# Rows of three layers split into fp16 halves in SBUF and turned by DMA instead of by TensorE

## The edit

A tile of layers 1 to 3 is now written twice by ScalarE, once in fp32 (`h32`, two slots that layer 0 uses too) and once in fp16 (`hs_hi`, three slots). GpSimd subtracts the two into `hs_lo`. SyncE issues two DMA transposes for a tile, which write `ht_*_hi` and `ht_*_lo` directly. The TensorE transposes of these layers and the two reads of their banks are gone.

```diff
+            def turn_rows(L, g):                       # SyncE
+                hi, lo, done = (ht_b_hi, ht_b_lo, turned_b) if L == 1 else (ht_a_hi, ht_a_lo, turned_a)
+                for t in range(NT):
+                    n = half_at[L, g, t]
+                    sp.wait_ge(half_lo, n + 1)
+                    if L == 2 and g > 0:
+                        sp.wait_ge(p_done, NPJ * (g - 1) + J_V[3] + t + 1)
+                    for dst, src in ((hi, hs_hi), (lo, hs_lo)):
+                        sp.dma_start_transpose(dst[:, :, t * P:(t + 1) * P], src[:, n % 3, :]).then_inc(done[t], 16)
...
-            for g in range(2, GROUPS):
-                load_rows(g)
-                store_rows(g - 2)
+            turn_rows(2, 0)
+            for g in range(1, GROUPS):
+                if g > 1:
+                    store_rows(g - 2)
+                turn_rows(1, g)
+                turn_rows(3, g - 1)
+                if g + 1 < GROUPS:
+                    load_rows(g + 1)
+                turn_rows(2, g)
...
-            def turn(L, g, t):                         # TensorE; turn1 of layer 1 is the same on h_b
-                dst = w_bank(w_turned(L, g) + t, t)
-                pe.wait_ge(h_ready[L], 4 * g + t + 1)
-                for c in range(NC):
-                    mm = pe.transpose(dst[:, c * P:(c + 1) * P], h_a[:, t % 2, c * P:(c + 1) * P], ident[:, :])
-                mm.then_inc(w_done, 1)
...
             def query(L, g, c):
                 dst = p_bank(g, J_Q[L] + c)
                 if c == 0:
-                    pe.wait_ge(w_lo_s, w_turned(L, g) + NT)
+                    for t in range(NT):
+                        pe.wait_ge(turned_a[t], turned_at(L, g))
...
+            def relu(L, src, g, t):                    # ScalarE
+                n, m = row_at[L, g, t], half_at[L, g, t]
                 act.wait_ge(nbias_ready[L], 4 * g + t + 1)
-                act.activation(h[:, t % 2, :], src[:, t, :], ACT.Relu, bias=nbias[:, L, t:t + 1],
-                               scale=rstd[:, L, t:t + 1]).then_inc(h_ready[L], 1)
+                row_free(n)
+                act.activation(h32[:, n % 2, :], src[:, t, :], ACT.Relu, bias=nbias[:, L, t:t + 1],
+                               scale=rstd[:, L, t:t + 1])
+                if m >= 3:
+                    L3, g3, t3 = halves_order[m - 3]
+                    act.wait_ge((turned_b if L3 == 1 else turned_a)[t3], turned_at(L3, g3))
+                act.activation(hs_hi[:, m % 3, :], src[:, t, :], ACT.Relu, bias=nbias[:, L, t:t + 1],
+                               scale=rstd[:, L, t:t + 1]).then_inc(half_hi, 1)
...
-            def turn_hi(L, g, t):                      # ScalarE
-                act.wait_ge(w_done, w_turned(L, g) + t + 1)
-                act.activation(tile_cols(ht_a_hi, t), chunks(bank_w[t % 2]), ACT.Copy).then_inc(w_hi_s, 1)
-            def turn_lo(L, g, t):                      # VectorE
-                dve.wait_ge(w_hi_s, w_turned_hi(L, g) + t + 1)
-                lo(tile_cols(ht_a_lo, t), chunks(bank_w[t % 2]), tile_cols(ht_a_hi, t), w_lo_s)
+            def rows_lo(L, g, t):                      # GpSimd
+                n, m = row_at[L, g, t], half_at[L, g, t]
+                pool.wait_ge(half_hi, m + 1)
+                pool.tensor_tensor(hs_lo[:, m % 3, :], h32[:, n % 2, :], hs_hi[:, m % 3, :], ALU.subtract)\
+                    .then_inc(half_lo, 1)
```

More of the change, by code:

```diff
@@ L76, in gnn_kernel @@
         work = sb("work", [P, NT, D], F32)
-        h_b = sb("h_b", [P, 2, D], F32)
-        h_a = sb("h_a", [P, 2, D], F32)
+        h32 = sb("h32", [P, 2, D], F32)
+        hs_hi, hs_lo = (sb(f"hs_{s}", [P, 3, D], F16) for s in ("hi", "lo"))
         ht_b_hi, ht_b_lo = (sb(f"ht_b_{s}", [P, NC, ROWS], F16) for s in ("hi", "lo"))
@@ L120, in gnn_kernel @@
         bank_b = [bank("bank_b0"), bank("bank_b1")]
[L123 to L126, removed]
+        NB, NPJ, NW, NS = 22, 28, 16, 8
+        NB_HI, NP_HI, NW_HI = 12, 24, 12
+        J_ADJ, J_PROJ0, J_M1 = 0, 4, 8
+        J_REL, J_SSQ, J_V1, J_OUT1 = 13, 15, (12, 14, 16, 17), 18
         J_Q = {2: 0, 3: 16}
@@ L139, in is_group, with turned_at @@
             return isinstance(g, int) and g == number
[L141 to L145, removed]
         def w_attended(L, g):
[L149 to L155, removed]
-        def w_attended_hi(L, g):
-            return NW_HI * g + (4 if L == 2 else 16 if is_group(g, GROUPS - 1) else 20)
+            return NW * g + (0 if L == 2 else 8)
+        def w_attended_hi(L, g):
+            return NW_HI * g + (0 if L == 2 else 8)
+        rows_order = [(L, g, t) for n in range(GROUPS + 1) for L, g in ((0, n), (1, n), (3, n - 1), (2, n))
+                      if 0 <= g < GROUPS for t in range(NT)]
+        halves_order = [key for key in rows_order if key[0]]
+        row_at = {key: n for n, key in enumerate(rows_order)}
+        half_at = {key: n for n, key in enumerate(halves_order)}
+        def turned_at(L, g):
+            return 32 * (g + 1 if L == 1 else 2 * g + (1 if L == 2 else 2))
         bias0_in, small_in, col_in, adj_in = (sem(n) for n in ("bias0_in", "small_in", "col_in", "adj_in"))
@@ L182, in gnn_kernel @@
         nbias_ready = [sem(f"nbias_ready{i}") for i in range(4)]
-        h_ready = [sem(f"h_ready{i}") for i in range(4)]
+        h0_ready, half_hi, half_lo = sem("h0_ready"), sem("half_hi"), sem("half_lo")
+        turned_b, turned_a = ([sem(f"turned_{n}{t}") for t in range(NT)] for n in "ba")
         xb0_ready = sem("xb0_ready")
@@ L247, in _ @@
                     sp.dma_start(bias0[:, :], b0.partition_broadcast(P)).then_inc(bias0_in, 16)
+                if n == 3:
+                    turn_rows(1, 0)
                 if n == 2:
@@ L255, in _ @@
             load_rows(1)
-            for g in range(2, GROUPS):
-                load_rows(g)
-                store_rows(g - 2)
+            turn_rows(2, 0)
[7 more added lines that the diff above has]
+                turn_rows(2, g)
             store_rows(GROUPS - 2)
+            turn_rows(3, GROUPS - 1)
             store_rows(GROUPS - 1)
@@ L327, in adj0 @@
                 dst = b_bank(g, J_ADJ + t)
-                pe.wait_ge(h_ready[0], 4 * g + t + 1)
+                pe.wait_ge(h0_ready, 4 * g + t + 1)
+                h = h32[:, row_at[0, g, t] % 2, :]
                 for c in range(NC):
-                    mm = pe.matmul(dst[:, c * P:(c + 1) * P], h_b[:, t % 2, c * P:(c + 1) * P], adj_norm_t[:, :],
+                    mm = pe.matmul(dst[:, c * P:(c + 1) * P], h[:, c * P:(c + 1) * P], adj_norm_t[:, :],
                                    start=(c == 0), stop=(c == NC - 1), skip_group_check=True)
@@ L350, in proj0 @@
                 rows_product(dst, "W0", HT_B, t).then_inc(b_done, 1)
-            def turn1(g, t):
-                dst = b_bank(g, J_T1 + t)
-                pe.wait_ge(h_ready[1], 4 * g + t + 1)
-                for c in range(NC):
-                    mm = pe.transpose(dst[:, c * P:(c + 1) * P], h_b[:, t % 2, c * P:(c + 1) * P], ident[:, :])
-                mm.then_inc(b_done, 1)
             def query1(g, c):
@@ L361, in query1 @@
                 if c == 0:
-                    pe.wait_ge(b_lo, NB * g + J_T1 + NT)
+                    for t in range(NT):
+                        pe.wait_ge(turned_b[t], turned_at(1, g))
                 cols_product(dst, "M1", HT_B, c).then_inc(b_done, 1)
@@ L407, in p_bank @@
                 return bank_p[j % 2]
-            def turn(L, g, t):
-                dst = w_bank(w_turned(L, g) + t, t)
-                pe.wait_ge(h_ready[L], 4 * g + t + 1)
-                for c in range(NC):
-                    mm = pe.transpose(dst[:, c * P:(c + 1) * P], h_a[:, t % 2, c * P:(c + 1) * P], ident[:, :])
-                mm.then_inc(w_done, 1)
             def query(L, g, c):
@@ L518, in body @@
                     turn_weights(2, ga, 3)
-                if b:
-                    turn1(gb, 0)
-                if a:
                     project2(ga, 0)
                     attend(2, ga, 2)
-                if b:
-                    turn1(gb, 1)
                 if first:
@@ L532, in body @@
                     multiply_m1(1)
-                if b:
-                    turn1(gb, 2)
                 if a:
                     project2(ga, 2)
-                if b:
-                    turn1(gb, 3)
                 if first:
@@ L547, in body @@
                 if b:
-                    for t in range(3):
+                    for t in range(4):
                         query1(gb, t)
[L550 to L555, removed]
                 if first:
@@ L559, in body @@
                     value1(gb, 0)
-                if a:
-                    turn(3, ga, 2)
-                if b:
                     relation1(gb)
-                if a:
-                    turn(3, ga, 3)
-                if b:
                     value1(gb, 1)
@@ L594, in body @@
                         value(3, ga, t)
[L595 to L598, removed]
```

(105 more changed lines are left out.)

## What the kernel has to compute

```python
for L in range(4):
    h = relu(layernorm(x))                       # 8192 rows of 512, fp32
    if L == 0: x = x + norm_adj @ (h @ W0) + b0
    if L == 1:                                   # q k^T masked by adj.T, rows scaled to norm 1, times v
        rel = adj.T * ((h @ Wq.T) @ (h @ Wk.T).T)
        x = x + (rel / norm(rel, axis=-1)) @ (h @ Wv.T)
    if L == 2:
        o = softmax_attention(h @ w_qkv, adj) @ w_proj + b_proj
        x = x + o + layernorm(o) * gamma + beta
    if L == 3: x = x + softmax_attention(h @ Wq + bq, h @ Wk + bk, h @ Wv + bv, adj)
```

## Baseline

| What | Value |
|---|---|
| time, median of 3 runs (lowest to highest) | 2286.74 us (2286.67 to 2288.59) |
| the profiled execution: its time, its span | 2284.23 us, 2282.4 us |
| TensorE busy | 2201.4 us, 96% of the span |
| VectorE, ScalarE, GpSimd busy | 1661.9, 1018.7, 952.6 us |
| chain that ended last, by engine | TensorE 80%, VectorE 11%, ScalarE 4% |
| DMA, HBM traffic | 20 GB/s over the span |
| granted TensorE clock, mean | 0.989 of full speed |

### Profiler output for the unedited kernel

The page is one execution under the profiler, slowest core; times in us unless marked ns, Lnnn a source line. Parts: engine busy times, 40 slices in busy tenths (PEclk is TensorE's granted clock), DMA queues, the critical chain, the costliest instruction groups (busy, mean ns, idle before and its releaser), DMA issues.

```text
span 2282.4 us, 42015 instructions
## 1 busy us (share of the span) xinstructions
PE 2201.4 (96%) x16753; PEld 1226.9 (54%) x16753; DVE 1661.9 (73%) x2827; ACT 1018.7 (45%) x1649; POOL 952.6 (42%) x1438
## 2 busy tenths in 40 slices
PE   7899999999999999999999999999999999999967
PEld 4455555555555555555555555555555555555534
DVE  4686777877677776777877687776777867677775
ACT  3544444444354534444444354534444444354433
POOL 4253444435354353444435354353434435354341
PEclk9899999999999999999999999999999999999988
DMA  5200000000000100000000000100001000000000
GB/s 171 93 1 19 20 11 29 1 29 11 19 20 1 38 2 19 20 10 29 2 28 11 20 20 1 38 1 19 20 6 33 1 24 15 19 20 1 19 1 19
DMA packets 26370, 49.13 MB, mean 22 GB/s; under 512 B 3520, under 2 KB 3520, under 8 KB 26176
## 3 DMA queue, kind: packets, MB, share of 16 engines
q1 hardware_dynamic: 26176, 46.45, 6.2%
HBM read 29.66 MB, written 16.78 MB: 20 GB/s over the span
## 4 chain that ended last, share of the span: by engine, by line
PE 80%; DVE 11%; ACT 4%; issue 2%; POOL 1%; DMA 0%; DVEq 0%; ACTq 0%; POOLq 0%; SPq 0%
PE bank_p L272 48%; PE bank_b L272 15%; DVE pt_lo L1091 4%; PE bank_s L440 4%; PE bank_b L330 2%; PE bank_w L448 2%; PE bank_b L374 2%; ACT pt_hi L730 2%; PE bank_w L461 2%; PE bank_b L356 1%; DVE bn L957 1%; PE bank_w L464 1%; DVE work L1112 1%; DVE x_late L1116 1%; PE bank_w L413 1%
## 5 line engine op out<-in xcount | busy, mean ns | idle before, releaser
L1349 POOL TENSOR_SCALAR var_eps<-mean_var 128x1 f32<-128x1 f32 x320 | 78.1, 244 | 805.9 <-DVE mean_var L960 802.7
L1367 POOL TENSOR_TENSOR work<-work,row_max 128x512 f32<-128x512 f32 x128 | 133.5, 1043 | 192.8 <-DVE row_max L1078 191.6
L1091 DVE SCALAR_TENSOR_TENSOR pt_lo<-bank_w,pt_hi 64x512 f16<-64x512 f32 x256 | 176.3, 689 | 40.5 <-ACT pt_hi L730 36.7
L1352 POOL TENSOR_TENSOR rstd<-var_eps,neg_half 128x1 f32<-128x1 f32 x320 | 190.3, 595 | 26.6
L272 PE MATMUL bank_p<-ht_a_hi,Q_hi 128*128 128x512 f16 x512 | 195.8, 382 | 3.6 <-DVE ht_a_lo L971 3.0
L1046 DVE SCALAR_TENSOR_TENSOR q_lo<-bank_p,bias_q,q_hi 64x512 f16<-64x512 f32 x128 | 95.5, 746 | 138.4 <-ACT q_hi L702 137.5
L272 PE MATMUL bank_p<-ht_a_hi,K_hi 128*128 128x512 f16 x512 | 194.2, 379 | 1.4 <-DVE q_lo L1049 1.0
L272 PE MATMUL bank_p<-ht_a_lo,Q_hi 128*128 128x512 f16 x512 | 195.6, 382 | 0.0
L272 PE MATMUL bank_p<-ht_a_hi,Q_lo 128*128 128x512 f16 x512 | 195.5, 382 | 0.0
L272 PE MATMUL bank_p<-V_hi,ht_a_hi 128*128 128x512 f16 x512 | 194.1, 379 | 0.0
L272 PE MATMUL bank_p<-ht_a_lo,K_hi 128*128 128x512 f16 x512 | 194.0, 379 | 0.0
(11 more groups left out here) (171 smaller groups left out, 6003.4 us busy)
## 6 DMA issues: line engine op xcount, KB each, us to landing
x_in<-in_x_dram SPq DMA_DIRECT2D x64, 256.0 KB, 2.6
out_dram<-x_late SPq DMA_DIRECT2D x64, 256.0 KB, 2.0
x_mid<-in_L_gnn_weight_dram SPq DMA_DIRECT2D x1, 1024.0 KB, 6.9
x_late<-in_L_gnn_Wq_dram SPq DMA_DIRECT2D x1, 1024.0 KB, 10.4
work<-in_L_gnn_Wk_dram SPq DMA_DIRECT2D x1, 1024.0 KB, 12.6
x_mid<-in_L_gnn_Wv_dram SPq DMA_DIRECT2D x1, 1024.0 KB, 10.6
x_late<-in_L_gnn_w_qkv_dram SPq DMA_DIRECT2D x1, 1024.0 KB, 5.0
work<-in_L_gnn_w_qkv_dram SPq DMA_DIRECT2D x1, 1024.0 KB, 7.3
```

Of the source, the lines that this page charges most:

```text
L1091: sub = dve.scalar_tensor_tensor(out=pt_lo[k, t % 2, :, k], scalar=PS, in1=pt_hi[k, t % 2, :, k], in0=bank_w[J_PT[t] % 2][k, :].rearrange( ...
L1352: pool.tensor_tensor(rstd[:, L, t:t + 1], var_eps[:, L, t:t + 1], neg_half[:, :], ALU.pow)\
L1367: pool.tensor_tensor(heads, heads, row_max[:, t, :].unsqueeze(2).broadcast_to((P, H, N)), ALU.subtract).then_inc(sub_ready[L], 1)
```

## Timing with the edit

Slower: a run takes 4.8% more time than it did.

The changed kernel takes 2398.39 us (median of 4 runs, 2397.4 to 2399.09) against 2287.57 us before: the ratio is 1.0484, 95% interval 1.0466 to 1.0502, so 111 us are lost, about 5%. The profiled execution has a span of 2397.3 us, 114.9 us more than before.

What follows compares the result with a forecast made beforehand. The prediction took TensorE, busy 96% of the span, as the bound. Per group, 0.6 us lost in layer 2, 2.2 lost in layer 3 and 0.8 gained in layer 1 made 2.0 lost, 30 us over 15 groups: 2315 us, range 2225 to 2440.

Steps and rivals of the forecast that it cites:

- What the change takes from TensorE: Turning rows of layers 1 to 3: 192 tiles no longer pass TensorE, 0.44 us each, 84 us in all.
- The transposes' time: Two DMA transposes of 128 KB for each tile: an estimated 4.8 us until both have landed.
- Layer 3: Query after the last shift, ready at 1136.1: passes and subtraction 3.2 us, then 4.8 us; it starts 2.2 us later.
- Layer 2: Query after the last tile's write: 1.5 us later by the transposes, less 0.9 us for two turns; 0.6 us lost.
- Layer 1: Its query has slack before it and keeps about 0.8 us of its gain in a group.
- The slack that was assumed: Spare time before layer 1's query, by which that layer keeps about 0.8 us of its gain.
- the prediction's own sum: Per group: 0.6 us lost in layer 2, 2.2 us in layer 3, 0.8 us gained in layer 1; 2.0 us lost.

## Afterwards

### Why the prediction had the direction right and the size wrong

The prediction was 2315 us, 28 us slower; 2398 us was measured, 111 us slower, inside a range that was wide (2225 to 2440 us). The main cause of what the forecast missed is that layer 3's rows come later, through GpSimd's subtractions between the shifts (a shift is the row offset that ScalarE needs before it can write a tile). From layer 1's query to layer 3's a group loses 5.0 us, 70 us in the 14 full groups. With the subtraction of layer 3 alone cut to 8 of 512 columns this stretch was 3.0 us shorter and 44 of the 111 us came back; with all subtractions cut so, 70; with layer 3 turned by TensorE again, 60. The landing of the transposes is the second cause. With the low halves' transposes left out 56 us came back, none of it in this stretch: it came from layer 2's wait, from a lower TensorE clock behind that wait (22 us when that alone was removed), and from the two ends of the kernel. These effects overlap, so their prices do not add up to 111. Which of the two causes is larger in all is not shown, since half of the transposes stayed in that run.

- **What the change takes from TensorE: right.** 192 tiles of 0.44 us, 84 us, was the forecast. TensorE is busy 56 us less, with the slowed matmuls counted in. None of it arrives, since TensorE idles some 171 us more.
- **The transposes' time: too high.** 4.8 us was estimated from the issue of a tile's pair to the last landing, and called the weakest term; about 3.9 us was measured in layer 2, of which SyncE takes 1.2 to 1.3 us to issue each.
- **Layer 3: the step that failed.** The prediction put 2.2 us of loss on a group, by taking the last shift as ready when it was before and adding passes, subtraction and landing behind it. Measured were 5.0 us. What came behind the shift was shorter than put, 6.7 us instead of 8.0. But the shift itself came 4.1 us later relative to layer 1's query (19.5 us instead of 15.4, means of 14 groups), because the order of GpSimd puts each tile's subtraction, with the wait for two ScalarE passes, ahead of the next tile's shift. With the subtraction of layer 3 cut to 8 columns the last shift came 2.6 us earlier again. Of the rest, 1.4 us are there before the first of the four shifts, and 1.3 stay even with layer 3 back on TensorE, so they are not layer 3's own. The prediction counted the subtraction once, behind the last shift, though the text of the change has it between the shifts.
- **Not the order by itself.** Moving each subtraction of layer 3 behind the next shift returned 11 us only. The last shift came 1.8 us earlier, now held up by VectorE's statistics, and two subtractions and four transposes, issued one after the other, then stood behind it, which cost 1.0 us again.
- **Layer 2: the wait was put somewhat too high, its consequence was missed.** 0.6 us of loss was forecast; the way to layer 2's query became 0.16 us longer. But TensorE idles there for 3.2 us, 1.1 before. Its clock is lower behind that, and the next product takes 4.0 us instead of 2.6. Unread products in that gap gave back 22 us.
- **Layer 1: about right without the clock.** 0.8 us of gain was forecast; the stretch from layer 2's query to layer 1's lost 1.1 us, 1.55 us of which the filled gap removed, so it gains about 0.5 us without the clock. The slack that was assumed was used up: TensorE waits 1.6 us a group there for the landing.
- **The ends were left out.** The forecast multiplied a group by 15. Ahead of the first query of layer 2 the kernel lost 10.2 us and in the last part 9.6 us, where no other group's work covers a chain through ScalarE, GpSimd, SyncE and the DMA. No run isolated it, but the last part came back almost whole both without the low transposes (8.9 us) and with layer 3 on TensorE (8.5 us).
- **The direction owes something to luck.** With the measured 3.9 us in place of 4.8, the prediction's own sum loses 0.9 us less in layer 2 and in layer 3, which leaves 0.2 us a group, 3 us in all. The overestimate stood in for costs that were not in the sum.

What stays open: with 8 columns subtracted in all layers the stretch between the two queries is still 23.2 us, and TensorE still waits some 3.4 us in it for VectorE's low halves of layer 1. The reads of that layer stand in ScalarE's order behind the passes of layer 3, which may explain it, but it was not tried apart. Nor was a repair of the whole tried, such as the subtraction on VectorE. Where the 1.4 us ahead of the first shift come from is open too.

### What to carry to other kernels

When work moves from a full engine to one that is half idle, don't count its duration once: look where it falls in that engine's fixed order. If something that the other engines wait for stands behind it, its duration, and the wait for its own inputs, are paid in every round in which the engine was not waiting for something else anyway. Moving it in the order helps little when another engine's order closes the same loop. Idle time on the full engine can also cost after it is over, so read the granted clock behind each new wait.

### What the runs showed of the hardware

A DMA transpose of a 128x512 fp16 tile, 128 KB, lands 2.5 us after its issue (median); a plain load of 256 KB takes 2.7 us, a plain store of 256 KB 2.0 us. The Trainium skill, page "Advanced Engine Details and Errata", section "X-Bar Transpose (TRN2)", says that transposes by DMA are as fast as regular ones. Here the times to landing are near each other, but for half the bytes; no run has a plain DMA of 128 KB, so the runs do not show it for equal sizes. The issue is another matter: SyncE was taken up for 1.19 to 1.27 us by most of the transposes, 0.33 us by a plain load or store of 256 KB, and the 24 transposes of a group are all issued by it, one after the other.

An idle time of 3.2 us on TensorE, after a stretch at 2.4 GHz, was followed by matmuls of 0.63 instead of 0.38 us, at the lower of the two levels, 1.2 GHz, in 14 of 15 groups. With 0.6 to 0.9 us of idle time at the same place there was none of it in 15 groups, nor in the 14 groups that idled for 1.9 us in the kernel without the low transposes.

GpSimd's subtraction of an fp32 and an fp16 tile into fp16 took 1.15 us for 512 columns and 0.20 us for 8.
